# The loop over the sequences of an attention, written out on every engine

## The diff under test

The loop of `each_sequence` is replaced by a Python loop over all 32 sequences, so each of the four engines gets every body in line, with constants as its index. SyncE's loop and the loops of the feed-forward part stay.

```diff
         def each_sequence(eng, body):
 
-            for b in range(4):
+            for b in range(NB):
                 body(b, b % 2)
-            with eng.Fori(2, NB // 2 - 1) as i:
-                body(i * 2, 0)
-                body(i * 2 + 1, 1)
-            body(NB - 2, 0)
-            body(NB - 1, 1)
```

## The computation

```python
h = _layernorm(x) * (1 + ca) + sa
x = x + ga * attn(h)
h = _layernorm(x) * (1 + cb) + sb
x = x + gb * ffn(h)

def attn(x):
    normed = x * rsqrt(mean(x * x) + EPS)
    q, k, v = split(normed @ W_qkv.T + b_qkv)
    scores = where(causal_mask, -inf, einsum('bqhd,bkhd->bhqk', q, k))
    z = einsum('bhqk,bkhd->bqhd', softmax(scores, axis=-2), v)
    return z @ W_o.T + b_o

def ffn(x):
    scores = sigmoid(x @ gate_weight.T)
    # the best 2 of 4 groups of experts, in them the best 6 experts; weights cw
    ...
    return routed + shared + ANCHOR_ALPHA * anchor
```

## The kernel as it stood

| | |
|---|---|
| time, median of 3 runs | 1595.14 us (1592.12 to 1597.11) |
| time of the profiled execution | 1595.08 us |
| span of its profile | 1593.1 us |
| instructions in the profile | 43195 |
| PE busy | 1430.4 us (90%) |
| DVE busy | 1102.0 us (69%) |
| ACT busy | 973.5 us (61%) |
| POOL busy | 980.7 us (62%) |
| transfers of instructions, queues 14 and 8 | 85 packets, 0.70 MB and 20 packets, 0.33 MB |

### Its profile

The page is one execution under the profiler, slowest core; times in us unless marked ns, Lnnn a source line. Parts: engine busy times, 40 slices in busy tenths (PEclk is TensorE's granted clock), DMA queues, the critical chain, the costliest instruction groups (busy, mean ns, idle before and its releaser), DMA issues.

```text
span 1593.1 us, 43195 instructions
## 1 busy us (share of the span) xinstructions
PE 1430.4 (90%) x11021; PEld 1207.3 (76%) x11022; DVE 1102.0 (69%) x5257; ACT 973.5 (61%) x3360; POOL 980.7 (62%) x2189
## 2 busy tenths in 40 slices
PE   6999899899899899899899992499999999999998
PEld 5787677677777677677677771388888888888887
DVE  4778787787787787787787883466666666666665
ACT  4998787787787787787787890133333333333333
POOL 3666765765765765765765767355555555555554
PEclk9999999999999999999999996699999999999999
DMA  8311011011001011011011011011111111111110
GB/s 200 101 42 24 21 30 29 20 30 30 20 28 31 20 30 30 20 28 32 20 29 31 17 34 24 24 38 32 30 29 34 34 36 36 27 33 36 35 34 8
DMA packets 76329, 55.22 MB, mean 35 GB/s; under 512 B 32735, under 2 KB 69954, under 8 KB 76224
## 3 DMA queue, kind: packets, MB, share of 16 engines
q1 hardware_dynamic: 65120, 35.75, 8.5%
q0 software_dynamic: 11104, 18.44, 4.2%
HBM read 37.00 MB, written 19.03 MB: 35 GB/s over the span
## 4 chain that ended last, share of the span: by engine, by line
PE 44%; issue 20%; POOL 20%; ACT 7%; DVE 6%; DMA 1%; POOLq 1%; DVEq 0%; SPq 0%; ACTq 0%
PE bank L794 11%; PE bank L430 9%; PE bank L431 7%; PE bank L432 7%; PE bank L782 5%; POOL vn L1188 4%; ACT s_sb L1553 4%; DVE s_sb L1672 3%; PE bank L1383 2%; PE bank L1398 2%; POOL token_ids L635 1%; POOL rrms L1177 1%; POOL spare L403 1%; ACT qk_sb L1543 1%; ACT qk_sb L1544 1%
## 5 line engine op out<-in xcount | busy, mean ns | idle before, releaser
L1553 ACT ACTIVATE s_sb<-s_sb,smin 128x256 f32<-128x256 f32 (+1 forms) x1024 | 454.4, 454 | 151.5 <-DVE smin L1672 150.0
L1672 DVE CUSTOM_DVE_ANT_0 s_sb<-bank,causal 128x256 f32<-128x256 f32 (+1 forms) x1024 | 295.3, 353 | 57.0 <-issue 51.9
L1188 POOL TENSOR_TENSOR vn<-v_sb,rz 128x256 f32<-128x256 f32 x256 | 158.6, 620 | 217.0 <-DVE rz L1663 216.2
L850 ACT ACTIVATE act_sb<-bank 128x512 f32<-128x512 f32 x138 | 82.7, 599 | 256.9 <-PE bank L432 256.9
L403 POOL TENSOR_TENSOR spare<-ones 128x1 f32<-128x1 f32 x394 | 98.8, 251 | 194.7 <-DVE y_sb L924 184.3
L1398 PE MATMUL bank<-s_sb,vn 128*64 128x256 f32 (+1 forms) x2048 | 210.5, 351 | 2.1 <-POOL vn L1188 2.1
L1383 PE MATMUL bank<-qk_sb 64*128 64x256 f32 (+1 forms) x2048 | 207.5, 343 | 2.2 <-DVE v_sb L1654 2.2
L430 PE MATMUL bank<-wgu_hi,hT_hi 128*128 (+1 forms) x483 | 183.8, 380 | 24.8 <-issue 21.8
L1553 ACT ACTIVATION_READ_ACCUMULATOR s_sb<-s_sb,smin 128x1 f32 x1024 | 203.4, 199 | 0.0
L1383 PEld LDWEIGHTS bank<-qk_sb 64*128 64x128 f32 x2048 | 170.5, 192 | 39.0 <-issue 23.5
L891 DVE TENSOR_TENSOR prod_sb<-bank,act_sb 128x512 f32<-128x512 f32 x138 | 95.5, 692 | 131.7 <-PE bank L432 131.7
(11 more groups left out here) (232 smaller groups left out, 3452.4 us busy)
## 6 DMA issues: line engine op xcount, KB each, us to landing
mod_bc<-mod_table SPq DMA_DIRECT2D x32, 192.0 KB, 3.0
mod_bc<-mod_rows SPq DMA_DIRECT2D x32, 128.0 KB, 3.1
token_rows<-hrow SPq DMA_DIRECT2D x32, 128.0 KB, 2.6
token_rows<-x_all SPq DMA_DIRECT2D x32, 128.0 KB, 2.4
token_rows<-mod_bc SPq DMA_DIRECT2D x32, 128.0 KB, 2.6
stage<-in_L_attn_W_qkv_dram SPq DMA_DIRECT2D x1, 1536.0 KB, 8.0
token_rows<-cw SPq DMA_DIRECT2D x32, 48.0 KB, 1.7
ids_sb<-token_ids,place_sb POOLq DMA_INDIRECT x72, 2.7
```

Of the source, the lines that this page charges most:

```text
L1188: pool.tensor_tensor(vn[:, j % 4].rearrange("p k (h d) -> p k h d", d=DH), v_sb[:, :, j * P:(j + 1) * P].rearrange("p k (h d) -> p k h d", ...
L1553: ins = act.activation(s_sb[:, n, cols], s_sb[:, n, cols], ACT.Exp, bias=smin[:, n, k:k + 1], scale=-1.0, accum_out=zsum[:, j % 4, k, h:h ...
L1672: ins = dve.tensor_tensor_reduce(s_sb[:, n, cols], pS[j % 2 * 2 + h][:, cols], causal[:, cols], 1.0, 3e38, ALU.add, ALU.min, smin[:, n, k: ...
```

## Measured

Faster: a run takes 4.7% less time than it did.

With the loop written out the kernel takes 1519.13 us (1518.62 to 1520.93, 4 runs) against 1594.34 us for the kernel before in the same comparison: 75.2 us less, a ratio of 0.953 (95% interval 0.9512 to 0.9547).

A forecast was written before the change was run, and what follows sets the result against it. The prediction took TensorE to set the pace in the attention, and summed 1595 - 48 (12 jumps) - 26 (counts in registers) = 1521 us, with a range of 1503 to 1550 us.

The forecast's parts named there:

- 48 us for the jumps: Attention loop: each of 12 jumps back costs about 4 us of a 60 us pass, 48 us in all.
- 26 us for the registers: Attention sequences: constants in place of counts in registers take 28 us to about 27, 26 x 1.0 = 26 us.
- all engines halt in each pass: Attention loop: every 60 us, once per pass of two sequences, all of TensorE halts; about 4 us per jump.
- the place of the second part: Register cost: VectorE stands 1.7 us at issue ahead of its sort in each second sequence; helpers vanish with constants; 26 us.
- The rival: Written-out attention: fetching halts each of 26 sequences, 14 more halts at 4 us, about 1650 us; chance of slower 0.03.
- The milder form: Attention loop: only the jumps go, ending near 1547 us; no chance of its own given.

## Looking back

### Why the time fell by 75 us

**The main cause: VectorE's 12 jumps back, about 52 us.** At the end of each pass of two sequences VectorE stood for 2.5 us between two of its own instructions, and the others ran out of work behind it. With the loop put back on VectorE alone the kernel took 1571.39 us, 52.3 us more than written out; with the loop on the three others alone it took 1543.97 us, and no sequence was longer for a jump; with 5 jumps of VectorE in place of 12 there were exactly five long sequences, of 30.2 to 31.1 us against 26.8 us, and the kernel took 1536.48 us. In the 12 us from 489 us on, in such a halt, TensorE counts 55 matmuls (4 + 9 + 20 + 22), in 12 us at the same place of the written-out kernel 98 (33 + 31 + 34). The last of the four windows, from the kernel before:

```profile
498.00:501.00 3.00, 3.00 (x22) 2.62 (x23) 1.34 (x11) 1.26 (x4) 0.16 (x2) 0.71 0.00 0
```

A halt of 2.5 us costs 4.4 us. Part of what it costs beyond its length is TensorE's clock. In the kernel before it was granted at 0.50 for 3.4 us behind six of the jumps and for 6.8 us behind the other six, and the sequences with these jumps took 31.2 to 31.6 us and 32.7 to 32.9 us. So 3.4 us at the lower level cost about 1.2 us, an estimate from this difference. With the loop on VectorE alone it was 3.4 us behind every jump; where the 0.7 us come from that then remain of the 4.4 us wasn't separated.

**The second part, about 25 us: the loops of the other three engines, apart from their jumps.** GpSimd's five helper instructions a sequence are 15.2 us of it, shown by putting them back alone (1534.33 us). The other 9.6 us (24.8 - 15.2) lie with the loops of TensorE, ScalarE and GpSimd; how they are shared among these, and what brings them, wasn't separated.

The prediction, point by point:

- It forecast 1521 us with a range of 1503 to 1550 us; 1519.13 us came. It named the right two parts and their order: 48 us for the jumps (measured 52.3 us, 4.4 us each where 4 us were taken) and 26 us for the registers (24.8 us).
- That all engines halt in each pass was read as one halt of the whole core. It is VectorE's alone: with the three others looping the sequences took an even 27.7 us, with a jump and without.
- The step that failed is the place of the second part. The prediction put it on VectorE, by 1.7 us of "issue" ahead of its sort and by dips in TensorE's work at the start of a sequence (3.23 and 3.25 of 4 us busy). Both stay in the written-out kernel: the sort still waits 1.6 us a time, now shown as a wait for GpSimd's `sel`, and the dips are 3.24 of 4 us. With the loop on VectorE alone the sequences without a jump took 26.8 us, as written out, so VectorE's registers and helpers cost nothing. The second part lies with the three other engines (24.8 us), and 15.2 us of it with GpSimd's helpers. The size of 1 us a sequence came out near (0.9 us) by luck, on grounds that didn't hold.
- The rival, in which every written-out sequence has to fetch its instructions and halts, didn't come: all 27 intervals from the fifth sequence on are 26.8 or 26.9 us.
- The milder form, in which only the jumps go and the time ends near 1547 us, is what the kernel with the loop left on the three others comes close to (1543.97 us).

Why VectorE alone halts comes out of two things together. The first is a fetch: at each of VectorE's 12 jumps in the kernel before a packet of instructions starts 1.0 to 1.3 us behind the branch, and the next instruction comes 2.76 to 3.02 us behind it, while the three other loops move no instructions and go on after 0.24 to 0.31 us. It goes with the length of a pass: 359 instructions on VectorE, 242 on ScalarE and 190 on GpSimd; a loop of six sequences on ScalarE, with 718 in a pass, was fetched again too, with 2.44 to 2.62 us from branch to next instruction. The second is the work left: ScalarE had enough issued to run on through the fetch, and that kernel took 1518.0 us, while VectorE's last issued instruction ended 0.46 us behind its branch (at 487.48 us in the kernel before). That the branch waits for the packet is argued from their going together at every jump looked at. The length from which a pass is fetched again wasn't measured, and it isn't one for all engines, as TensorE's pass of 999 instructions wasn't fetched. The Trainium skill, Runtime: NRT & Kernel Launch, section Instruction fetch mechanics, gives the rule that a jump out of the window of fetched instructions waits for a fetch, and the trace agrees with it by VectorE's two packets beside a halt of 2.48 us.

### What to carry to other kernels

Look at each engine's timeline where a loop jumps back: the engine that stands at "issue" between two of its own instructions is the one to write out, and the waits of the others there are only its echo. An engine that still has work issued can jump, and even fetch, for nothing, as ScalarE did here. A pause that TensorE shares costs more than its length, here 4.4 us for 2.5 us, in part since the matmuls after it run at the lower clock; so price a jump by the distance between two passes, not by the idle time. Before a wait that is told as "issue" is booked as overhead, see whether a small instruction behind the wait hides its releaser.

### What the runs showed of the hardware

- A jump of VectorE halted it for 2.44 to 2.73 us, in passes of 359 and of 708 instructions; with VectorE written out, the jumps of TensorE, ScalarE and GpSimd left no trace in the length of a sequence (27.7 us with and without).
- From a branch to the engine's next instruction it was 2.44 to 3.05 us where a packet of instructions came about 1 us behind the branch (passes of 359 and 708 on VectorE, of 718 on ScalarE), and 0.24 to 0.31 us in the loops that moved no instructions (242 on ScalarE, 190 on GpSimd, 999 on TensorE).
- Written out, the four engines streamed their code with every sequence at 26.8 to 26.9 us: 41 packets of 8 KB on queue 14 and 34 of 16 KB on queue 8 in 500 us.
- After a halt of TensorE of about 2.5 us in the kernel before, its granted clock fell to 0.50, for 3.4 us at six of the jumps and for 6.8 us at the other six, and went back to 1.00.
